# A routed feed-forward block on one core: hidden index in turns of 16, three scalar tiles, and transposes by DMA for two of four batches

**Profiler page.** One profiled execution on the slowest core, in us unless ns is written; L12 is line 12 of the kernel. 1 busy time (PEld: TensorE's weight loads), 2 busy tenths in 40 slices (PEclk: granted clock), 3 DMA queues, 4 the chain that ended last, 5 costly groups with the idle time before them and its releaser, 6 DMA issues.

```text
span 145.1 us, 3131 instructions
## 1 busy us (share of the span) xinstructions
PE 133.7 (92%) x1174; PEld 115.7 (80%) x1174; DVE 86.2 (59%) x208; ACT 64.4 (44%) x154; POOL 83.8 (58%) x107
## 2 busy tenths in 40 slices
PE   6488689889999899999999999999999999999982
PEld 6356478767888698888989889997998988888861
DVE  0058987986896589683667586547388232523322
ACT  4038675358676844334644234344333415332120
POOL 5383596105599969778456337546465634655570
PEclk9999999999999999999999999999999999999999
DMA  1999991001451000254200002540000156400002
GB/s 31 330 405 398 389 403 64 0 2 25 154 189 66 0 2 16 71 176 160 76 5 0 0 10 64 179 174 2 5 0 0 32 181 210 153 5 0 0 0 72
DMA packets 11375, 14.69 MB, mean 101 GB/s; under 512 B 1056, under 2 KB 8928, under 8 KB 11360
## 3 DMA queue, kind: packets, MB, share of 16 engines
q1 hardware_dynamic: 11072, 14.03, 27.4%
q10 hardware_dynamic: 288, 0.46, 1.1%
HBM read 13.08 MB, written 1.41 MB: 100 GB/s over the span
## 4 chain that ended last, share of the span: by engine, by line
PE 68%; DMA 7%; DVE 6%; ACT 6%; POOL 5%; issue 4%; SPq 1%; POOLq 1%; DVEq 0%; ACTq 0%
PE bank L300 16%; PE bank L302 16%; PE bank L301 16%; PE bank L432 5%; PE bank L342 4%; DMA tok_sb<-in_tok 4%; POOL act L858 3%; PE bank L319 3%; PE bank L310 2%; PE bank L326 2%; DMA rows<-scal_dram 2%; DMA scal_dram<-scalT 2%; ACT att L596 1%; PE bank L375 1%; POOL down_hl L849 1%
## 5 line engine op out<-in xcount | busy, mean ns | idle before, releaser
L858 POOL TENSOR_TENSOR act<-act,rows 128x512 f32<-128x512 f32 (+1 forms) x24 | 28.3, 1180 | 22.1 <-DVE act L1058 20.7
L864 POOL TENSOR_TENSOR a_lo<-act,a_hi 128x512 f16<-128x512 f32 (+1 forms) x24 | 26.1, 1089 | 14.5 <-ACT a_hi L678 14.5
L1054 DVE SCALAR_TENSOR_TENSOR act<-act,bank 128x512 f32<-128x512 f32 (+1 forms) x24 | 15.4, 640 | 30.6 <-ACT act L672 30.5
L678 ACT CAST a_hi<-act 128x512 f16<-128x512 f32 (+1 forms) x24 | 14.0, 583 | 35.4 <-POOL act L858 35.4
L300 PE MATMUL bank<-down_hl,a_hi 128*128 128x256 f16 x88 | 24.0, 272 | 0.7 <-POOL a_lo L864 0.5
L300 PE MATMUL bank<-xT_hi,up_hi 128*128 128x256 f16 x88 | 24.0, 273 | 0.0
L301 PE MATMUL bank<-xT_lo,up_hi 128*128 128x256 f16 x88 | 24.0, 273 | 0.0
L302 PE MATMUL bank<-xT_hi,up_lo 128*128 128x256 f16 x88 | 24.0, 273 | 0.0
L302 PE MATMUL bank<-xT_hi,gate_lo 128*128 128x256 f16 x88 | 24.0, 273 | 0.0
L300 PE MATMUL bank<-xT_hi,gate_hi 128*128 128x256 f16 x88 | 24.0, 273 | 0.0
L301 PE MATMUL bank<-xT_lo,gate_hi 128*128 128x256 f16 x88 | 24.0, 273 | 0.0
(11 more groups left out here) (120 smaller groups left out, 265.1 us busy)
## 6 DMA issues: line engine op xcount, KB each, us to landing
rows<-scal_dram SPq DMA_DIRECT2D x44, 128.0 KB
w<-in_weights SPq DMA_DIRECT2D x8, 352.0 KB, 7.7
tok_sb<-in_tok SPq DMA_DIRECT2D x8, 256.0 KB, 8.0
out<-tok_sb SPq DMA_DIRECT2D x8, 128.0 KB, 1.8
down<-in_downT SPq DMA_DIRECT2D x1, 896.0 KB, 11.8
down<-in_downT SPq DMA_DIRECT2D x1, 512.0 KB, 9.7
tok_sb<-in_tok SPq DMA_DIRECT2D x3, 128.0 KB, 9.4
scal_dram<-scalT SPq DMA_DIRECT2D x8, 44.0 KB
```

What stands on the lines that cost most here:

```text
L678: act.copy(a_hi[:, n % A_SLOTS, 0:width(n)], act32[:, n % SLOTS, 0:width(n)]).then_inc(s_ahi, 1)
L858: pool.tensor_tensor(act32[:, n % SLOTS, 0:wide], act32[:, n % SLOTS, 0:wide], by_row, ALU.mult).then_inc(s_a, 1)
L864: pool.tensor_tensor(a_lo[:, n % A_SLOTS, 0:wide], act32[:, n % SLOTS, 0:wide], a_hi[:, n % A_SLOTS, 0:wide], ALU.subtract).then_inc(s_alo, 1)
L1054: dve.scalar_tensor_tensor(act32[:, slot, 0:wide], act32[:, slot, 0:wide], 1.0, bank[GATE[r]][:, 0:wide], ALU.add, ALU.mult).then_inc(s_gp, 1)
```

**Timings so far.**

- time, median of 3 runs (lowest to highest): 146.82 us (146.75 to 147.39)
- profiled execution, its own time: 146.92 us
- its span in the profile: 145.1 us
- PE busy: 133.7 us (92%), 1174 matmuls
- DVE, ACT, POOL busy: 86.2, 64.4, 83.8 us
- loads and stores: 14.69 MB in 11375 packets
- chain that ended last: PE 68%, DMA 7%, DVE 6%, ACT 6%, POOL 5% of the span

**Reference program.**

```python
x = x + tanh(g_xattn) * xattn(layernorm(x), ctx)       # x: 4 x 256 x 256, ctx: 4 x 256 x 128
#   q, k = ctx @ Wq.T + bq, ctx @ Wk.T + bk;  att = softmax(q @ k.T);  x_m = x @ att.T
x = x + tanh(g_ffn) * ffn(layernorm(x))
#   scores = softmax(x @ gate_w.T) over 64; w_e keeps the top 8, 0 elsewhere
#   flat = w_e[:, inv_map]                              # 8 groups of 8
#   scalar = flat.sum(-1); soft = softmax(where(flat == 0, -1e9, flat))
#   xg = x + soft @ mask_up_w                           # one xg per group
#   a = silu(xg @ gate_proj) * (xg @ up_proj)           # 8 groups of 176 hidden columns: GI = 1408
#   y = sum over groups of scalar * (a @ down_proj)
```

**Change tried.** The hidden columns are put in another order on the host, in turns of 16 columns from each of four groups, so that every chunk of the first four groups has the same pattern of scalars, every chunk of the last four another, and the chunk between them (`SPLIT`) a third: three tiles of scalars a batch instead of 11, read by a broadcast access. `inv_map` comes in the same transfer as the constants. The weights come in pieces of 256, 448, 320 and 384 columns instead of four of 352, and a `mu_block` takes its columns in strided runs of 16. For batches 2 and 3, the normalised x is split in SBUF and transposed by DMA, as are the stacked weights; both transposes are issued by SP, ahead of the scalars of their batch. The loads and the program order of all engines for the first three batches are written anew; the last batch keeps its loop.

```diff
...
+TURN = 16
+RUN = SG * TURN
+
+STARTS = (0, 2 * P, EDGE, 8 * P, GI)
+PIECES = len(STARTS) - 1
+WIDEST = max(b - a for a, b in zip(STARTS, STARTS[1:]))
...
+def kind_of(c):
+
+    return 0 if c < SPLIT else 1 if c == SPLIT else 2
...
+def turns():
+
+    run, turn, i = np.meshgrid(np.arange(GI // RUN), np.arange(SG), np.arange(TURN), indexing="ij")
+    runs = GI // RUN // 2
+    group, inner = run // runs * SG + turn, run % runs * TURN + i
+    return (group * INNER + inner).reshape(-1)
...
             def scalar_rows(b):
 
                 sp.wait_ge(s_scTc, b + 1)
-                for t in range(TB):
-                    sp.dma_start(scal_dram[b, :, t * P:(t + 1) * P].rearrange("(g r) t -> g r t", g=G),
-                                 scalT[t * G:(t + 1) * G, b:b + 1, :].to_broadcast([G, INNER // BLOCK, P])
-                                 ).then_inc(s_scD, 16)
-                sp.wait_ge(s_scD, 16 * TB * (b + 1))
-                for i in range(UNITS):
-                    if b >= ROW_SLOTS:
-                        sp.wait_ge(s_a, UNITS * (b - ROW_SLOTS) + i + 1)
-                    for c in chunks_of(i):
-                        sp.dma_start(rows[:, b % ROW_SLOTS, c, :],
-                                     scal_dram[b, c * Q:(c + 1) * Q, :].rearrange("q (a t) -> q a t", a=1)
-                                     .to_broadcast([Q, BLOCK, L])).then_inc(s_rows[b % ROW_SLOTS][i], 16)
+                sp.dma_start(scal_dram[b].rearrange("r (t n) -> (r t) n", t=TB), scalT[:, b, :]).then_inc(s_scD, 16)
+                sp.wait_ge(s_scD, 16 * (b + 1))
+                if b >= ROW_SLOTS:
+                    sp.wait_ge(s_a, UNITS * (b - ROW_SLOTS + 1))
+                for kind in range(KINDS):
+                    first = kind * TURNS // 2
+                    sp.dma_start(rows[:, b % ROW_SLOTS, kind, :],
+                                 scal_dram[b, first:first + TURNS, :].rearrange("r (a t) -> r a t", a=1)
+                                 .to_broadcast([TURNS, TURN, L])).then_inc(s_rows[b % ROW_SLOTS][kind], 16)
+
+            def transpose_x(b):
+
+                sp.wait_ge(s_x2hi, b + 1)
+                sp.wait_ge(s_x2lo, b + 1)
+                sp.dma_start(xT[:, b, :, :, :].rearrange("p h k (t n) -> p (h k t) n", n=P),
+                             xh2_hl[:, b - BY_DMA, :, :, :, :].rearrange("p h k t n -> p (h k t n)"), transpose=True
+                             ).then_inc(s_x2D[b], 16)
+
+            def transpose_stack(b):
+
+                sp.wait_ge(s_stkhi, b + 1)
+                sp.wait_ge(s_stk, b + 1)
+                sp.dma_start(stkT[:, b, :, :].rearrange("p s (t n) -> p (s t) n", n=P),
+                             stk[:, b, :, :, :].rearrange("p s t n -> p (s t n)"), transpose=True
+                             ).then_inc(s_stD[b], 16)
...
-            sp.dma_start(inv_i[:, :], inv_map.partition_broadcast(P)).then_inc(ld["inv"], 16)
+            load(ld_ctx[1], at[1], at[1] + O_X)
             load(ld_x[0], at[0] + O_X, at[0] + O_XT)
-            load(ld_ctx[1], at[1], at[1] + O_X)
+            load_weights(0, 1)
+            load_weights(0, 0)
+            load(ld_xT[0], at[0] + O_XT, at[1])
...
             scalar_rows(0)
             scalar_rows(1)
+            transpose_x(2)
             store(0)
+            transpose_stack(2)
+            transpose_x(3)
             scalar_rows(2)
+            transpose_stack(3)
             scalar_rows(3)
...
+            def wait_x(b):
+                if b < BY_DMA:
+                    pe.wait_ge(s_x2lo, b + 1)
+                else:
+                    pe.wait_ge(s_x2D[b], 16)
+
+            def wait_stack(b):
+                if b < BY_DMA:
+                    pe.wait_ge(s_stTc, b + 1)
+                else:
+                    pe.wait_ge(s_stD[b], 16)
...
+                first = p // 2 * SG
+                for g in range(first, first + SG):
+                    def turns_of(tile):
+                        return tile.rearrange("p (r g i) -> p r g i", g=SG, i=TURN)[:, :, g - first, :]
+
+                    dst = turns_of(bank[MU_BANK[n % 2]][:, 0:size(p)])
                     for k in range(KD):
-                        pe.matmul(dst, pad_window(k, g), w_hi[w][:, k, cols], start=(k == 0), stop=False)
-                        i = pe.matmul(dst, pad_window(k, g), w_lo[w][:, k, cols], start=False, stop=(k == KD - 1))
+                        pe.matmul(dst, pad_window(k, g), turns_of(w_hi[w][:, k, columns(p)]), start=(k == 0), stop=False)
+                        i = pe.matmul(dst, pad_window(k, g), turns_of(w_lo[w][:, k, columns(p)]),
+                                      start=False, stop=(k == KD - 1))
...
             project(0)
+            project(1)
             energy(0)
-            project(1)
+            energy(1)
             att_transpose(0)
-            energy(1)
             mix(0)
             mu_block(0, 0)
+            mu_block(0, 1)
             att_transpose(1)
-            mu_block(0, 1)
             xh2_transpose(0)
             mix(1)
+            logits(0)
             early_x(0, 1)
...
+            energy(3)
+            unit(6, 0)
+            unit(6, 1)
+            unit(7, 0)
+            unit(7, 1)
+            unit(8, 1)
+            logits(2)
+            unit(8, 0)
+            att_transpose(3)
             down(3)
...
             def x2_hi(b):
-                act.wait_ge(s_x2T, b + 1)
-                act.copy(xT_hi[:, :, tokens(b)], xh2T_bank(b)[:, :].rearrange("p (k n) -> p k n", k=KD)
-                         ).then_inc(s_x2hi, 1)
+                if b < BY_DMA:
+                    act.wait_ge(s_x2T, b + 1)
+                    act.copy(xT[:, b, 0, :, :], xh2T_bank(b)[:, :].rearrange("p (k n) -> p k n", k=KD)
+                             ).then_inc(s_x2hi, 1)
+                else:
+                    act.wait_ge(s_xh2, b + 1)
+                    act.copy(xh2_hl[:, b - BY_DMA, 0, :, :, :].rearrange("p k t n -> p t k n"),
+                             xh2[:, span(b), :].rearrange("p t (k n) -> p t k n", k=KD)).then_inc(s_x2hi, 1)
...
-                pool.wait_ge(s_rows[b % ROW_SLOTS][i], 16 * len(chunks_of(i)) * (b // ROW_SLOTS + 1))
-                by_row = rows[:, b % ROW_SLOTS, 2 * i:2 * i + len(chunks_of(i)), :].rearrange("p c t -> p (c t)")
-                pool.tensor_tensor(act32[:, n % SLOTS, 0:wide], act32[:, n % SLOTS, 0:wide], by_row, ALU.mult
-                                   ).then_inc(s_a, 1)
+                kinds = [kind_of(c) for c in chunks_of(i)]
+                for kind in sorted(set(kinds)):
+                    pool.wait_ge(s_rows[b % ROW_SLOTS][kind], 16 * (b // ROW_SLOTS + 1))
+                by_row = rows[:, b % ROW_SLOTS, kinds[0]:kinds[-1] + 1, :].to_broadcast([P, len(kinds), L])
+                act = act32[:, n % SLOTS, 0:wide].rearrange("p (c t) -> p c t", t=L)
+                pool.tensor_tensor(act, act, by_row, ALU.mult).then_inc(s_a, 1)
...
```

More of the change, by code:

```diff
@@ L64, in chunks_of, with block_kernel @@
     return range(2 * i, min(2 * i + 2, NJ))
+def kind_of(c):
+    return 0 if c < SPLIT else 1 if c == SPLIT else 2
 def piece_of(column):
-    return column // PIECE
+    return sum(column >= first for first in STARTS[1:])
+def turns():
[3 more added lines that the diff above has]
+    return (group * INNER + inner).reshape(-1)
 def mu_at(column):
     return column if column < EDGE else column + P
-def block_kernel(nc, tok, misc, weights, downT, inv_map, scal_dram, out):
+def block_kernel(nc, tok, misc, weights, downT, scal_dram, out):
     with ExitStack() as ctx:
@@ L121, in block_kernel @@
         den, dinv, scal = sb("den", [P, T, G]), sb("dinv", [P, T, G]), sb("scal", [P, B, P])
[L122 to L125, removed]
+        sums = sb("sums", [P, T, G])
+        stk = sb("stk", [P, B, 2, TB, P], F16)
+        stkT = sb("stkT", [P, B, 2, L], F16)
+        scalT = sb("scalT", [2 * TURNS * TB, B, P])
+        rows = sb("rows", [P, ROW_SLOTS, KINDS, L])
         act32 = sb("act32", [P, SLOTS, 2 * L])
@@ L130, in block_kernel, with w_part, w_fp32 @@
         neg_mu = cst[:, K_NEG:K_NEG + 1]
+        def w_part(p, w):
+            first, n = KD * (2 * STARTS[p] + w * (STARTS[p + 1] - STARTS[p])), STARTS[p + 1] - STARTS[p]
+            return w32[:, first:first + KD * n]
+        def w_fp32(p, w):
+            return w_part(p, w).rearrange("p (k n) -> p k n", k=KD)
         def ctx_part(b):
@@ L167, in y_out @@
             return bank[Y[t]][:, 0:D]
-        ld = {n: sem("ld_" + n) for n in ("misc", "inv")}
+        ld = {n: sem("ld_" + n) for n in ("misc",)}
         ld_ctx = [sem(f"ld_ctx{b}") for b in range(B)]
@@ L188, in block_kernel @@
         s_mv2, s_rstd2, s_xh2 = sem("mv2_ready"), sem("rstd2_ready"), sem("xh2_ready")
+        s_x2D = [sem(f"xT{b}_by_dma") for b in range(B)]
+        s_stD = [sem(f"stackT{b}_by_dma") for b in range(B)]
         s_x2T, s_x2hi, s_x2lo = sem("xh2T_ready"), sem("xT_hi_ready"), sem("xT_lo_ready")
@@ L194, in block_kernel @@
```

(282 more changed lines are left out.)

270 lines of the change are left out of this document (108 added, 162 removed).

**After the run.** Run time went down by 4.2%.

The changed kernel takes 141.07 us, the median of 4 runs (140.62 to 143.40), beside 147.10 us (146.75 to 147.68) of the kernel before; the ratio is 0.9576, with a 95% interval of 0.9525 to 0.9627. The execution of 143.40 us counts as slow, being over 1.5% above the fastest of its kernel, and the ratio leaves it out. The profiled execution took 140.95 us, with a span of 139.2 us instead of 145.1 us.

The account below looks back on a forecast made before the run. TensorE was taken to bound the kernel where most of the change acts, without a gap from 75 to 90 us. The sum was 146.8 - 1.3 - 0.9 + 0.5 = 145.1 us, range 142.6 to 147.8.

Parts of the forecast that it names:

- work off TensorE: Batches 2 and 3: transposes of stacked weights (0.22 us a batch) and normalised x (0.44 us) leave TensorE, saving 1.3 us.
- the start: Between 8 and 20 us: batch 1's projection and energies fill TensorE's 2.7 us idle; net gain a third, 0.9 us.
- late transposes: Four added DMA transposes: the first, ahead of batch 2's logits, was put down for 0.5 us of stall.
- the case that would have made the kernel slower: Each of four DMA transposes comes 1 us late, TensorE waits: 4 us, 148.6 us; slower by over 0.5% had chance 0.20.
- the price of a projection: At the start, batch 1's projection takes 2.09 us and stands ahead of the first energies, counting against the gain.
- The three scalar tiles: In the middle, where TensorE is busy without a gap, fewer or faster transfers of scalars are worth nothing.

**Why the prediction had the direction and not the size.**

The prediction was 145.1 us and the measured time is 141.07 us, outside its range of 142.6 to 147.8 us. Its sum took 1.3 us for work off TensorE and 0.9 us for the start, and added 0.5 us for late transposes.

**The work taken off TensorE was right.** The transposes of batches 2 and 3 were priced at 2 x (0.44 + 0.22) = 1.32 us from their pieces in the chain of waits. With the same number of transposes put back into the changed kernel, their results unread, the stretch from the first batch's units to the last batch's grew from 83.56 to 84.88 us: 1.32 us.

**The stall by the DMA transposes did not come.** 0.5 us was put down for them, and 4 us in the case that would have made the kernel slower. The first, of 128x1024 fp16, took 1.3 us to issue on SP and landed 3.4 us after its issue, some 1.4 us ahead of the matmuls that read it, and TensorE waited for none.

**The start was the step that failed.** It was priced by TensorE's idle time between 8 and 20 us, as "a net gain of a third of the idle time, 0.9 us". It brought some 5 us, and mainly by loads that landed earlier and a TensorE that ran at its full rate sooner; the idle time of that stretch grew from 2.7 to 3.4 us. Measured at one matmul in the last batch, where the changed kernel is 124.60 - 118.09 = 6.51 us ahead, all but the 1.32 us of the transposes is won by the start and the new order: 5.2 us. Three things were missing from the sum.

The first, and the main cause, is the head of the DMA queues. Before, the first load in SP's queue spread `inv_map`, 256 bytes, over 128 partitions. It is 32 KB and landed after 4.9 us. While it ran, all engines of the DMA together moved 49 GB/s from 2 to 3 us and 132 GB/s from 3 to 4 us, against 227 and 382 GB/s after. The load that TensorE's first projection waits for was not even in that queue, as ACT issues it, and still it landed at 5.9 us and not at 4.1 us. These are the kernel before's stretches and loads (queue, KB, us to landing), and then the same load of the changed kernel:

```profile
2.00:3.00 1.00, 1.00 (x12) 1.00 (x11) 0.00 (x0) 0.99 (x2) 0.42 (x1) 1.00 0.36 49
3.00:4.00 1.00, 1.00 (x11) 0.86 (x9) 0.00 (x0) 0.14 (x1) 0.00 (x0) 1.00 0.39 132
...
tok_sb<-in_tok ACTq DMA_DIRECT2D x1, 258.0 KB, 5.2
...
inv_i<-in_inv_map SPq DMA_DIRECT2D x1, 32.0 KB, 4.9
```

```profile
tok_sb<-in_tok ACTq DMA_DIRECT2D x1, 258.0 KB, 3.4
```

The low rate follows inv_map: without its own load the kernel before moved 162 and 380 GB/s in these two stretches, and with that load put back the changed kernel moved 49 and 131 GB/s. The prediction gave inv_map no price. With only the head of the queues as in the change (inv_map with the constants, and the 128 KB load ahead of the 256 KB one) the kernel before took 144.33 us instead of 147.29 us, ratio 0.9815 (0.9759 to 0.9871), and was 2.81 us ahead at the last batch. With inv_map's own load put back, the changed kernel took 144.70 us instead of 141.07 us, and was 3.19 us behind there: in its trace the first projection began 1.7 us later, and eight matmuls of batch 1's mix, behind an idle time, ran at half rate and took 3.56 us instead of 1.89 us. So this part is worth some 3 us: 2.8 and 3.2 us at the marker, 3.0 and 3.6 us in the times.

On the size of that load, the Trainium skill (DMA: Bandwidth & Descriptors, Specifications) names 512 bytes as the least transfer for line rate. The trace fits this and does not test it: the kernel before has 497 packets under 512 bytes in its first 22 us and the changed kernel 368, and the load's 128 packets of 256 bytes are the difference but for one. Whether the small size, the one source row that 128 packets share, or just its place ahead of all others made it slow, no run here parts.

The second is the clock, and it works through the first. The chain of the kernel before had shown it: the first projection took 2.09 us, and the same work for another batch less than half as long (start us, us, what):

```profile
67.61 0.95 PE bank L310 x4
```

The prediction took 2.09 us for the price of a projection "there", as if it would stay. It was the price at the lower of the two levels, 1.2 GHz: before, TensorE went idle for 1.81 us after the warm-up matmuls and then ran its projections and the first energies at half rate. With a longer warm-up alone, and the data no earlier, the same matmuls took 1.27, 1.10 and 1.03 us instead of 2.07, 2.04 and 1.70 us, and the time fell from 147.12 to 145.81 us. And with inv_map merged alone, the traced execution had its projection 0.95 us earlier, but 0.86 us were still idle and the rate stayed at half: it took 146.69 us, almost no gain. (One of the four executions of that kernel took 143.81 us; it was not traced.)

Of this the Trainium skill (TensorE: Matmul & The Clock Gate, What's actually happening) says that the throttled level is where the engine starts, and that activity lifts it. The trace agrees: the 26 warm-up matmuls of 128 columns took 2.96 us, 0.11 us each, twice the 0.055 us of the later fp16 transposes of the same width.

**The third is the rest of the new order, which the prediction looked at only between 8 and 20 us.** The rest, 6.51 - 1.32 - 2.81 to 3.19 = 2.0 to 2.4 us, is what is left for the new program order, the other loads and the smaller pieces. It is a difference of single executions, and the start of one program has varied by 1.65 us between two of them, so its size is rough. A part of it can be read in the waits. These are TensorE's waits of the kernel before (us in total, times, longest):

```profile
PE bank L310 <- DMA tok_sb<-in_tok: 1.8, 1, 1.8
PE bank L326 <- DVE att L965: 1.8, 2, 1.5
...
PE bank L375 <- ACT weT L624: 1.0, 2, 0.5
PE bank L319 <- ACT qT L583: 0.8, 2, 0.7
PE bank L380 <- DVE scal L1028: 0.7, 1, 0.7
```

and these are the changed kernel's:

```profile
PE bank L382 <- DVE att L1133: 1.4, 1, 1.4
PE bank L398 <- ACT attT L700: 1.2, 2, 0.7
...
PE bank L366 <- DMA tok_sb<-in_tok: 0.3, 1, 0.3
```

The waits for the copied top weights (two of 0.5 us, at 28 and 49 us), for q (0.8 us) and for the scalars (0.7 us, at 30 us) have gone. In their place TensorE waits 1.4 us for the normalised x of batch 0 (line 1133 writes it, in the buffer that the profile names att) and 1.2 us for the copied attention, where the kernel before waited 1.8 us for the softmax (line 965). The kernel before with only the head of the queues changed still had the 1.0 and the 0.7 us. Both lie outside the stretch from 8 to 20 us that the prediction looked at, and the routing of batch 0 is what the new order moves ahead: its logits start at 18.43 us, behind the mix of batch 1, and not behind an early unit at 23.67 us. But the earlier logits are not what removed these waits: with TensorE's old start order put back in the changed kernel, and the other engines' orders left as they were, the logits began at 22.98 us and neither wait came back. It may be that in the new order other work stands between the transpose of the top weights and the matmul that reads their copy, and ahead of the transpose of the scalars, which that run had kept. That run made a new wait of 2.5 us and took 145.45 us, and so shows nothing of the size of this share, which no run isolates.

**The three scalar tiles** were said to be worth nothing in the middle, and no wait of TensorE names them on either side. POOL waited 1.2 us for the first of them before and 1.3 us after. In the chain of the kernel before, batch 0's trip of the scalars (2.57 and 2.73 us) leads on through POOL and ACT to TensorE's second 0.5 us wait for the top weights, at 49 us; so up to half a microsecond may have hung on them there. The chain's share of DMA fell from 7% to 2%, and the 14.69 MB to 10.99 MB. They were not tried alone.

**What to carry to other kernels.**

A small transfer that is issued first can hold back loads of other queues too: with a 32 KB broadcast put back ahead of the others, TensorE's first matmuls began 1.7 us later (5.91 us instead of 4.18 us), though another engine issues the load they wait for. Such a broadcast can ride with a transfer that is issued anyway. A stretch in which the same matmul takes twice as long as later is a cost that can be taken away, so compare equal work early and late in the chain before putting its early duration into a sum. Price a start by what the first useful instruction waits for and by the engine's rate, and not by the idle share of a stretch.

**What was not expected of the hardware.**

The granted clock of the profile does not show the level at the start. In the kernel before it reads 1.00 in every microsecond from 4 to 13 us, while projections and energies take twice their later time. In the changed kernel with inv_map's own load put back, the 0.50 from 19 to 21 us is recorded, and the matmuls there take twice as long as well. The Trainium skill (TensorE: Matmul & The Clock Gate, Seeing it yourself) warns that the records of the clock are not to be trusted alone; this case agrees.

The same idle time does not always have the same effect. 0.86 us behind the warm-up left the projections at half rate in one execution, and 2.00 us behind a warm-up of two matmuls fewer (the changed kernel has 24) left them at the full one in another. Executions of one kernel lay up to 3.4 us apart (143.81 to 147.23 us with inv_map merged alone), so in a start like this a single time says little, and for what lies past the start the stretch between two markers says more.
